# Running sums by one long scan a step, and a count table read four values at a time

## The chip, the cores and the metric

The kernel runs on one core of a Trainium2 chip. The metric is the device time of one execution in microseconds (us). Five engines work side by side, each with its own instruction queue: TensorE (PE in the rows; PEld is its weight load), VectorE (DVE), ScalarE (ACT), GpSimd (POOL) and SyncE (SP, which here only issues DMAs). They meet at semaphores. Before the change the median of three runs is 4738.73 us (4714.69 to 4740.76).

## The reference

The program is a graph network of four layers over 6,250 nodes with 64 features and 200,000 edges, sorted by their target node `dst`. Only the first layer has weights per edge, and most of the time goes there and into counting edges:

```python
src_h = h[src]
se = jnp.concatenate([src_h, eh], axis=-1)
msg = jax.nn.leaky_relu(se @ W_msg, NEG_SLOPE).reshape(E, H, d)
q = (jnp.concatenate([qrh, qeh], axis=-1) @ W_q / temp).reshape(E, H, d)
k = (se @ W_k).reshape(E, H, d)
att = jnp.sum(q * k, axis=-1)
m = jax.ops.segment_max(att, dst, num_segments=N)
e = jnp.exp(att - jax.lax.stop_gradient(m)[dst])
denom = jax.ops.segment_sum(e, dst, num_segments=N)
alpha = e / denom[dst]
agg = jax.ops.segment_sum(alpha[..., None] * msg, dst, num_segments=N)
```

The other three layers (a degree-normalized sum over three hops, one more sum over edges, and a mean in both directions) are products of the node features with a matrix of edge counts between node pairs. Each layer ends in a layer norm.

## The kernel before

**Edges and counts (0 to 3045 us).** The edges lie in 125 rows (partitions) of 1,600. A loop of 50 passes over a ring of four handles 8 edges per row at a time. GpSimd gathers the projections of the source nodes (L447), TensorE multiplies the edge features (L1247, L1248), VectorE forms message and score (L665 to L673), SyncE stores the messages in HBM, 65 columns wide (64 features and a one for the denominator). Beside it, TensorE builds the table of counts: `meet` (L1253) multiplies one-hot lists that VectorE wrote in `mark` (L676), eight products (meets) at a time, and adds them into one of four PSUM banks. A bank holds one pair of windows of four target nodes. When all meets of a pair are through, ScalarE takes the bank out (L1032) and clears it (L1037) in `catch` (L1020), 16 pairs to a block of 128 nodes, 49 blocks in all. Between the pairs it does one piece of work on the block before (`after`, L1043: 14 conversions of 128x896 values at L1067 and L1079, seven transposing DMAs at L1053, two stores). TensorE may begin the next pair in a bank only when ScalarE has counted `free` up (L1266).

How many meets a pair needs is data: the number stands in a table `done_need` in SBUF. ScalarE reads the 16 numbers of a block into registers at the block's start (L1024) and waits for each before its pair (L1031). As the edges are dense at low node numbers and thin at high ones, blocks follow each other slowly at first and quickly at the end.

**Weights.** When the last group is through, VectorE scans the scores for the largest of each node (L718 to L728), and ScalarE takes the exponent (L1106).

**Running sums (3078 to 3645 us).** The sum over a node's edges is taken from running sums along each row of 1,600 edges. A scan gives value = keep * value before + message, where `keep_on` is 0 at an edge where a new node begins. The messages come back from HBM in 20 runs of 80 edges (`RUN`) through a ring of four buffers `seg`, each [125, 80, 65]. SyncE loads a run (L374), GpSimd multiplies it by the weights (L482), VectorE scans it in 65 instructions, one for each column, with elements 65 apart, in place, each beginning with the last value of the run before (L750), ScalarE's queue stores it (L1114), and the buffer is free for the load of the run four later (L372). The store of a run waits until the next run is scanned (L1112), as that one reads its last values.

**Afterwards.** When all is stored, GpSimd gathers 49 times 128 rows of sums, one per node (L487), VectorE adds what came in from the row before (L823), and the hops over the counts follow (L1328, L1341) to the end.

## Time and profile before

| | us |
|---|---|
| median of three runs | 4738.73 (4714.69 to 4740.76) |
| the profiled execution | 4705.1 |
| its span, first to last instruction | 4703.3 |
| PE busy | 3603.6 |
| POOL busy | 2580.2 |
| DVE busy | 2259.2 |
| ACT busy | 1448.6 |

The engines run in parallel, so the busy times sum to more than the span, and no one of them says what an edit is worth. The stage has to be looked at: until 3045 us TensorE is nearly always busy, from 3100 to 3622 us VectorE is, and from 3830 us on it is TensorE again. The share of the first stage that the change touches is the time in which TensorE waits for ScalarE there.

### The profile page before, as it was taken

Reading aid. Unit: us, or ns where it says so; the run is one execution under the profiler, and the core shown is the slowest. Engines: PE = TensorE matmul, PEld = TensorE weight load, DVE = VectorE, ACT = ScalarE, POOL = GpSimd, SP = SyncE. Lnnn points to the kernel's source line nnn. Section 1 sums busy time; section 2 is a strip of 40 time slices with the busy share of each in tenths; the row PEclk is TensorE's granted clock in tenths of the full one; section 3 lists DMA queues with packets and bytes.
Section 4 is the critical chain, followed back from the end, with each engine's and each line's share of the span. In section 5 each row is a group of like instructions: output and inputs, shape, how many; then the busy total and the mean of one; then the engine's idle time right before and its main releaser. Section 6 shows DMA issues by size and latency. Waiting matters only on the chain. (4 is left out here: it accounts for less than half of the span.)

```text
span 4703.3 us, 76533 instructions
## 1 busy us (share of the span) xinstructions
PE 3603.6 (77%) x24515; PEld 2895.5 (62%) x24516; DVE 2259.2 (48%) x4413; ACT 1448.6 (31%) x2398; POOL 2580.2 (55%) x2001
## 2 busy tenths in 40 slices
PE   2199999999999999999988888800001348999998
PEld 2167777777767677666666666500001248999998
DVE  7344444444444444444444444579998161133213
ACT  0000234444445555656565656600000000000000
POOL 4788888888887777777777667445342400000000
PEclk9755555555555555555555555555555569999999
DMA  5144777889999899999998999757665137888885
GB/s 120 45 113 118 144 179 179 190 188 192 201 205 198 217 206 209 216 203 216 206 213 195 205 202 213 174 145 212 195 191 169 55 106 253 291 294 291 294 283 186
DMA packets 966893, 906.72 MB, mean 193 GB/s; under 512 B 754019, under 2 KB 841091, under 8 KB 961679
## 3 DMA queue, kind: packets, MB, share of 16 engines
q1 hardware_dynamic: 151339, 504.40, 36.1%
q10 hardware_dynamic: 681500, 288.90, 29.3%
q0 software_dynamic: 133904, 111.19, 11.3%
q8 instruction: 123, 2.02, 0.2%
q14 instruction: 27, 0.22, 0.0%
HBM read 556.83 MB, written 266.98 MB: 175 GB/s over the span
## 5 line engine op out<-in xcount | busy, mean ns | idle before, releaser
L447 POOL DMA_INDIRECT rows_mem<-node_projections,gidx x1600 | 2082.1, 1301 | 477.7 <-issue 460.8
L1247 PE MATMUL ps<-w_edge,feats 64*125 64x128 f32 x3200 | 1258.4, 495 | 60.0 <-DVE rows_mem L668 57.9
L1248 PE MATMUL ps<-wq,feats 128*125 128x64 f32 x3200 | 1088.4, 442 | 0.0
L1248 PEld LDWEIGHTS ps<-wq,feats 128*125 128x125 f32 x3200 | 788.4, 308 | 362.1 <-issue 362.1
L1247 PEld LDWEIGHTS ps<-w_edge,feats 64*125 64x125 f32 x3200 | 784.6, 304 | 323.8 <-issue 167.7
L665 DVE TENSOR_TENSOR rows_mem<-ps,rows_mem 125x256 f32<-125x256 f32 x400 | 169.7, 424 | 1484.4 <-PE ps L1248 1086.0
L1032 ACT ACTIVATE count_mem<-ps,sixteen 128x392 f16<-128x392 f32 x784 | 452.6, 577 | 1267.6 <-PE ps L1267 919.1
L1267 PE MATMUL ps<-count_mem 128*128 128x196 f16 x3136 | 600.3, 367 | 146.4 <-ACT ps L1037 131.8
L1267 PEld LDWEIGHTS ps<-count_mem 128*128 128x128 f16 x3136 | 468.9, 154 | 208.1 <-issue 170.3
L750 DVE TENSOR_TENSOR_SCAN seg<-keep_on,seg 125x80 f32<-125x80 f32 x1300 | 499.1, 462 | 34.9 <-POOL seg L482 31.5
L1328 PE MATMUL ps<-mem_a,ring 128*128 128x128 f16 (+1 forms) x7203 | 411.1, 220 | 67.0 <-DVE mem_a L871 67.0
L1328 PEld LDWEIGHTS ps<-mem_a,ring 128*128 128x128 fp8e4 x7203 | 410.7, 98 | 67.1 <-issue 67.1
L1037 ACT ACTIVATE ps<-ps 128x392 f32<-128x392 f32 x784 | 380.0, 485 | 160.7 <-issue 104.1
L1286 PE MATMUL ps<-ident,seg 125*65 125x125 f32 x1 | 0.5, 473 | 557.7 <-DVEq L763 557.7
L1079 ACT ACTIVATE count_mem<-count_mem,sixteen 128x896 fp8e4<-128x896 f16 x343 | 354.5, 1035 | 118.8 <-issue 115.4
L681 DVE TENSOR_TENSOR count_mem<-turned_lists,key_no 128x1568 f16<-128x1568 f16 x392 | 378.9, 967 | 23.4 <-PE ps L1267 23.3
L482 POOL TENSOR_TENSOR seg<-seg,mem_a 125x5200 f32<-125x5200 f32 x20 | 231.3, 11569 | 270.2 <-DMA seg<-messages 270.1
L1067 ACT ACTIVATE count_mem<-count_mem,sixteen 128x896 fp8e4<-128x896 f16 x343 | 355.2, 1036 | 53.6 <-issue 52.5
L1286 PEld LDWEIGHTS ps<-ident,seg 125*65 125x65 f32 x1 | 0.2, 185 | 557.8 <-DVEq L763 557.8
L896 DVE SCALAR_TENSOR_TENSOR node_mem<-ps,node_mem 128x192 f32<-128x192 f32 (+2 forms) x70 | 29.9, 434 | 569.2 <-ACT node_mem L1138 569.2
L1328 PE MATMUL ps<-xs_next,ring 128*128 128x128 f16 x4802 | 274.4, 220 | 6.7 <-issue 6.7
L1328 PEld LDWEIGHTS ps<-xs_next,ring 128*128 128x128 fp8e4 x4802 | 273.9, 98 | 7.1 <-issue 7.1
(226 smaller groups left out, 2173.9 us busy)
## 6 DMA issues: line engine op xcount, KB each, us to landing
ring<-capped_counts SPq DMA_DIRECT2D x245, 784.0 KB, 4.6
feats<-in_edge_q SPq DMA_DIRECT2D x200, 500.0 KB, 6.4
counts_to_turn<-count_mem ACTq DMA_DIRECT2D x49, 1568.0 KB
feats<-in_edge_k SPq DMA_DIRECT2D x200, 250.0 KB, 4.3
messages<-msg_mem SPq DMA_DIRECT2D x200, 227.5 KB
seg<-messages SPq DMA_DIRECT2D x20, 2275.0 KB
running_sums<-seg ACTq DMA_DIRECT2D x20, 2275.0 KB
capped_counts_turned<-count_mem ACTq DMA_DIRECT2D x49, 784.0 KB
```

The costliest lines, as they stand in the source:

```text
L447: gp.indirect_dma_start(gat[:, u, j, :], None, table, bass.IndirectOffsetOnAxis(ap=gidx[:, u, j:j + 1], axis=0), bounds_check=last_node, o ...
L482: gp.tensor_tensor(seg[:, u, :, :], seg[:, u, :, :], exp_w[:, bass.ds((RING * i + u) * RUN, RUN)].unsqueeze(2).to_broadcast([ROWS, RUN, MS ...
L681: ins = v.tensor_tensor(one_hot[:, s, :, :, :], values[:, bass.ds(o * OCT, OCT)].rearrange("p (q k) -> p q k", k=2).unsqueeze(2).to_broadc ...
L750: ins = v.tensor_tensor_scan(seg[:, u, :, c], keep_on[:, bass.ds(g * RUN, RUN)], seg[:, u, :, c], 0.0 if first else seg[:, (u - 1) % RING, ...
L1032: sc.activation(caught[:, s, :, nodes], held.rearrange("p (n h) -> p h n", h=BLOCKS), ACT.Copy if raw else ACT.Relu, **({} if raw else dic ...
L1037: sc.activation(held, held, ACT.Copy, scale=0.0).then_inc(to.free, 1)
L1067: ins = sc.activation(capped_t[:, cols], caught[:, cols], ACT.Relu, bias=sixteen[:, 0:1], scale=-1.0, saturate=False)
L1079: ins = sc.activation(capped_c[:, cols], turned[:, cols], ACT.Relu, bias=sixteen[:, 0:1], scale=-1.0, saturate=False)
L1247: pe.matmul(o[:, 0:2 * DIM], kf[h * DIM:(h + 1) * DIM, u, c * ROWS:(c + 1) * ROWS], w_edge[h * DIM:(h + 1) * DIM, :], start=True, stop=True)
L1248: m = pe.matmul(o[:, 2 * DIM:3 * DIM], qf[:, u, t * ROWS:(t + 1) * ROWS], wq[:, :], start=True, stop=True)
L1267: pe.matmul(windows[:, bass.ds(places[q], KEYS)], in_lane[:, s, q // 2, :, q % 2], in_key[:, s, q // 2, :, q % 2], start=False, stop=False ...
L1328: m = pe.matmul(tile_of(stage, s, width), slot[:, j, s * LANES:(s + 1) * LANES], xs[k % 2][:, b0 + j, 0:width], start=(lot == 0 and j == 0 ...
```

## The change

Two parts that have nothing to do with each other.

**The running sums** go in 40 runs of 40 edges. GpSimd's multiplication goes; VectorE multiplies (the new L755), and writes the product column by column into `by_col` [125, 2, 65, 40], so that one scan of 2,600 elements takes the place of 65 of 80. At the first edge of each column the scan must not go on from the end of the column before, so `keep_on` is copied out there into `keep_first` and set to zero, and one small instruction over 65 elements adds keep_first times the last value of the run before (L760). The scan needs `keep_on` for all 65 columns: ScalarE spreads it into `keep_cols` (`spread_keep`, L1124). ScalarE also copies the sums back into the layout of edges (`sums_by_row`, L1127) into the buffer `seg`, from where it stores them. GpSimd does nothing in this stage now.

**The table** `done_need` is read by ScalarE four values at a time, before the pairs 0, 4, 8 and 12 of a block, in place of 16 before pair 0.

```diff
--- before.py
+++ after.py
@@ -33,7 +33,7 @@
 RING = 4
 SUB = 40
 SUBS = COLS // SUB
-RUN = 80
+RUN = 40
 RUNS = COLS // RUN
@@ -188,6 +188,9 @@
         sb = allocator(ph)
         seg = sb("seg", [ROWS, RING, RUN, MSGW], F32)
         keep_on = sb("keep_on", [ROWS, COLS], F32)
+        by_col = sb("by_col", [ROWS, 2, MSGW, RUN], F32)
+        keep_cols = sb("keep_cols", [ROWS, 2, MSGW, RUN], F32)
+        keep_first = sb("keep_first", [ROWS, RUNS], F32)
         row_keep = sb("row_keep", [ROWS, 1], F32)
         row_diag = sb("row_diag", [ROWS, ROWS], F32)
         tail_t = sb("tail_t", [MSGW, 2, ROWS], F32)
@@ -254,8 +257,8 @@
         search_v, search_pe, lists_out, steps_in = sem("search_v"), sem("search_pe"), sem("lists_out"), sem("steps_in")
         seg_in = [sem(f"seg_in{u}") for u in range(RING)]
         seg_out = [sem(f"seg_out{u}") for u in range(RING)]
-        weighed, scanned, node_listed, into_pe, ends_in = (
-            sem("weighed"), sem("scanned"), sem("node_listed"), sem("into_pe"), sem("ends_in"))
+        weighed, carried, keep_ready, keep_spread, by_row, scanned, node_listed, into_pe, ends_in = (
+            sem("weighed"), sem("carried"), sem("keep_ready"), sem("keep_spread"), sem("by_row"), sem("scanned"), sem("node_listed"), sem("into_pe"), sem("ends_in"))
         nt_ready, nt_t, nt_copied, nt_mm, nt_out = (
             sem("nt_ready"), sem("nt_t"), sem("nt_copied"), sem("nt_mm"), sem("nt_out"))
         class Count:
@@ -475,14 +478,9 @@
             for u in range(RING):
                 gp.wait_ge(msg_out[u], BOTH * ITERS)
             gp.iota(node_of[:, :], [[1, PADDED]], base=0, channel_multiplier=0, allow_small_or_imprecise_dtypes=True).then_inc(node_listed, 1)
-            gp.wait_ge(exp_done, 2)
-            with gp.Fori(0, RUNS // RING) as i:
-                for u in range(RING):
-                    gp.wait_ge(seg_in[u], BOTH * (i + 1))
-                    gp.tensor_tensor(seg[:, u, :, :], seg[:, u, :, :],
-                                     exp_w[:, bass.ds((RING * i + u) * RUN, RUN)].unsqueeze(2).to_broadcast([ROWS, RUN, MSGW]), ALU.mult).then_inc(weighed, 1)
             for u in range(RING):
                 gp.wait_ge(seg_out[u], BOTH * (RUNS // RING))
+            gp.wait_ge(line_pe, 5)
             for b in range(BLOCKS):
                 gp.indirect_dma_start(agg[:, b, :], None, sums, bass.IndirectOffsetOnAxis(ap=last_i[:, b:b + 1], axis=0),
                                       bounds_check=last_edge, oob_is_err=False).then_inc(ends_in, 16)
@@ -741,18 +739,33 @@
             v.wait_ge(node_listed, 1)
             step(v.tensor_scalar(node_of[:, :], node_of[:, :], row_first[:, 0:1], None, ALU.is_equal))
 
-            def run_sums(i, u, first=False):
+            run_firsts = keep_on[:, :].rearrange("p (g t) -> p g t", t=RUN)[:, :, 0]
+            step(v.tensor_copy(keep_first[:, :], run_firsts))
+            settled()
+            step(v.memset(run_firsts, 0.0))
+            settled()
+            v.nop().then_inc(keep_ready, 1)
+
+            def run_sums(i, u, first=False, second=False):
                 g = RING * i + u
+                w = u % 2
+                v.wait_ge(seg_in[u], BOTH * (i + 1))
+                if not (first or second):
+                    v.wait_ge(by_row, g - 1)
+                v.tensor_tensor(by_col[:, w, :, :], seg[:, u, :, :].rearrange("p t c -> p c t"),
+                                exp_w[:, bass.ds(g * RUN, RUN)].unsqueeze(1).to_broadcast([ROWS, MSGW, RUN]), ALU.mult).then_inc(weighed, 1)
                 v.wait_ge(weighed, g + 1)
                 if not first:
                     v.wait_ge(scanned, g)
-                for c in range(MSGW):
-                    ins = v.tensor_tensor_scan(seg[:, u, :, c], keep_on[:, bass.ds(g * RUN, RUN)], seg[:, u, :, c],
-                                               0.0 if first else seg[:, (u - 1) % RING, RUN - 1, c:c + 1], ALU.mult, ALU.add)
-                ins.then_inc(scanned, 1)
+                    v.scalar_tensor_tensor(by_col[:, w, :, 0], by_col[:, 1 - w, :, RUN - 1], keep_first[:, bass.ds(g, 1)],
+                                           by_col[:, w, :, 0], ALU.mult, ALU.add).then_inc(carried, 1)
+                    v.wait_ge(carried, g)
+                v.wait_ge(keep_spread, g + 1)
+                column = by_col[:, w, :, :].rearrange("p c t -> p (c t)")
+                v.tensor_tensor_scan(column, keep_cols[:, w, :, :].rearrange("p c t -> p (c t)"), column, 0.0, ALU.mult, ALU.add).then_inc(scanned, 1)
 
             for u in range(RING):
-                run_sums(0, u, first=(u == 0))
+                run_sums(0, u, first=(u == 0), second=(u == 1))
             with v.Fori(1, RUNS // RING) as i:
                 for u in range(RING):
                     run_sums(i, u)
@@ -769,7 +782,7 @@
             settled()
             v.nop().then_inc(line_v, 1)
             v.wait_ge(line_pe, 6)
-            step(v.tensor_scalar(into[:, :], ps[0:ROWS, 2, 0:MSGW], keep_on[:, 0:1], ends_here[:, 0:1], ALU.mult, ALU.mult))
+            step(v.tensor_scalar(into[:, :], ps[0:ROWS, 2, 0:MSGW], keep_first[:, 0:1], ends_here[:, 0:1], ALU.mult, ALU.mult))
             settled()
             v.nop().then_inc(line_v, 1)
 
@@ -1021,14 +1034,15 @@
 
                 caught, turned, _, _, capped_t, capped_c = views
                 before = caught[:, 1 - s, :, :].rearrange("p h c -> p (h c)")
-                _, needs = nc.values_load_multi_w_load_instructions(
-                    bass.at_runtime_partition(done_need[0:1, :], b // (LANES // BLOCK_PAIRS))[:, bass.ds((b % (LANES // BLOCK_PAIRS)) * BLOCK_PAIRS, BLOCK_PAIRS)],
-                    engines=[mybir.EngineType.Activation], min_val=CREDIT + 1, max_val=OCTS * OCT + CREDIT)
                 for j in range(BLOCK_PAIRS):
+                    if j % BANKS == 0:
+                        _, needs = nc.values_load_multi_w_load_instructions(
+                            bass.at_runtime_partition(done_need[0:1, :], b // (LANES // BLOCK_PAIRS))[:, bass.ds((b % (LANES // BLOCK_PAIRS)) * BLOCK_PAIRS + j, BANKS)],
+                            engines=[mybir.EngineType.Activation], min_val=CREDIT + 1, max_val=OCTS * OCT + CREDIT)
                     bank = j % BANKS
                     held = ps[:, bank, 0:PAIR]
                     nodes = slice(j * 2 * WIN, (j + 1) * 2 * WIN)
-                    sc.wait_ge(to.met, needs[j])
+                    sc.wait_ge(to.met, needs[j % BANKS])
                     sc.activation(caught[:, s, :, nodes], held.rearrange("p (n h) -> p h n", h=BLOCKS), ACT.Copy if raw else ACT.Relu,
                                   **({} if raw else dict(bias=sixteen[:, 0:1], scale=-1.0))).then_inc(to.caught, 1)
                     if not first:
@@ -1106,13 +1120,31 @@
             sc.activation(exp_w, seg_f, ACT.Exp).then_inc(exp_done, 2)
 
 
-            with sc.Fori(0, RUNS // RING) as i:
+            def spread_keep(g, w):
+                sc.activation(keep_cols[:, w, :, :], keep_on[:, bass.ds(g * RUN, RUN)].unsqueeze(1).to_broadcast([ROWS, MSGW, RUN]), ACT.Copy).then_inc(keep_spread, 1)
+
+            def sums_by_row(g, u):
+                sc.activation(seg[:, u, :, :], by_col[:, u % 2, :, :].rearrange("p c t -> p t c"), ACT.Copy).then_inc(by_row, 1)
+                sc.wait_ge(by_row, g + 1)
+                for rows in ROW_PARTS:
+                    sc.dma_start(sum_rows[rows, bass.ds(g * RUN, RUN), :].rearrange("p t c -> p (t c)"),
+                                 seg[rows, u, :, :].rearrange("p t c -> p (t c)")).then_inc(seg_out[u], 16)
+
+            sc.wait_ge(keep_ready, 1)
+            spread_keep(0, 0)
+            spread_keep(1, 1)
+            with sc.Fori(0, RUNS // RING - 1) as i:
                 for u in range(RING):
                     g = RING * i + u
-                    sc.wait_ge(scanned, g + 2)
-                    for rows in ROW_PARTS:
-                        sc.dma_start(sum_rows[rows, bass.ds(g * RUN, RUN), :].rearrange("p t c -> p (t c)"),
-                                     seg[rows, u, :, :].rearrange("p t c -> p (t c)")).then_inc(seg_out[u], 16)
+                    sc.wait_ge(scanned, g + 1)
+                    spread_keep(g + 2, u % 2)
+                    sums_by_row(g, u)
+            for u in range(RING):
+                g = RUNS - RING + u
+                sc.wait_ge(scanned, g + 1)
+                if g + 2 < RUNS:
+                    spread_keep(g + 2, u % 2)
+                sums_by_row(g, u)
 
 
             def product_copies(k, part):
@@ -1283,7 +1315,7 @@
                 pe.transpose(ps[0:ROWS, 2, 0:1], line_c[:, k:k + ROWS], ident[0:1, 0:1]).then_inc(line_pe, 1)
 
             pe.wait_ge(line_v, 5)
-            pe.transpose(ps[0:MSGW, 0, 0:ROWS], seg[:, RING - 1, RUN - 1, :], ident[0:ROWS, 0:ROWS])
+            pe.transpose(ps[0:MSGW, 0, 0:ROWS], by_col[:, (RUNS - 1) % 2, :, RUN - 1], ident[0:ROWS, 0:ROWS])
             pe.matmul(ps[0:MSGW, 1, 0:ROWS], ones[0:ROWS, 0:MSGW], row_diag[:, :], start=True, stop=True).then_inc(line_pe, 1)
             pe.wait_ge(line_v, 6)
             pe.transpose(ps[0:ROWS, 2, 0:MSGW], into_t[:, 0:ROWS], ident[0:MSGW, 0:MSGW]).then_inc(line_pe, 1)
```

On ScalarE, at the start of a block inside the loop over blocks (`done_need` is the table; an ISA row is an instruction on registers or semaphores; the ACTIVATE with `sixteen` takes a bank out, the one on 128x896 is a conversion, the one `ps<-ps` clears the bank). Before:

```order
L1024 ISA
L1024 TENSOR_LOAD done_need
L1024 ISA x32
L1032 ACTIVATE count_mem<-ps,sixteen 128x49x8
L1064 REGISTER_ALU
L1067 ACTIVATE count_mem<-count_mem,sixteen 128x896
L1036 REGISTER_ALU
L1037 ACTIVATE ps<-ps 128x392
```

And with the change, from the clearing of the fourth bank on, where before no read stood:

```order
L1051 ACTIVATE ps<-ps 128x392
L1039 ISA
L1039 TENSOR_LOAD done_need
L1039 ISA x8
L1046 ACTIVATE count_mem<-ps,sixteen 128x49x8
L1067 DMA_TRANSPOSE count_mem<-counts_to_turn 128x896
```

A read with 8 register instructions stands there now, and again before pairs 8 and 12; the one at the block's start has 8 in place of 32.

On VectorE, where the running sums begin (`mem_a` holds the weights; order names a scan SCALAR_TENSOR_TENSOR). Before, from the last step ahead of it:

```order
L742 TENSOR_SCALAR node_of<-node_of,row_first 125x6272
L750 SCALAR_TENSOR_TENSOR seg<-keep_on,seg 125x80 x260
L756 UNCONDITIONAL_BRANCH
L756 ISA
L750 ISA
L750 SCALAR_TENSOR_TENSOR seg<-keep_on,seg 125x80 x65
```

Now:

```order
L740 TENSOR_SCALAR node_of<-node_of,row_first 125x6272
L743 COPY keep_first<-keep_on 125x40
L745 MEMSET keep_on 125x40
L755 TENSOR_TENSOR by_col<-seg,mem_a 125x2600
L765 SCALAR_TENSOR_TENSOR by_col<-keep_cols,by_col 125x2600
L755 TENSOR_TENSOR by_col<-seg,mem_a 125x2600
L760 SCALAR_TENSOR_TENSOR by_col<-by_col,keep_first 125x65
L765 SCALAR_TENSOR_TENSOR by_col<-keep_cols,by_col 125x2600
```

Three instructions a run of 40 edges stand where 65 a run of 80 stood.

On ScalarE in the same stage, one step of the loop before, which is two stores alone:

```order
L1114 ISA
L1114 DMA running_sums<-seg 112x5200
L1114 ISA
L1114 DMA running_sums<-seg 13x5200
```

and now:

```order
L1124 ACTIVATE keep_cols<-keep_on 125x2600
L1127 ACTIVATE seg<-by_col 125x2600
L1130 ISA
L1130 DMA running_sums<-seg 112x2600
L1130 ISA
L1130 DMA running_sums<-seg 13x2600
```

Two passes over 2,600 elements now stand between the end of a scan and the store of its run; each store is half as large.

## Rows read from the trace of the kernel before

**Rows 1.** TensorE's granted clock in 40 equal slices of the span, in tenths of full speed.

```profile
PEclk9755555555555555555555555555555569999999
```

**Rows 2.** Two stretches of the first stage: length, busy time of each engine, clock.

```profile
core 0: us, PE busy (x) PEld busy (x) DVE busy (x) ACT busy (x) POOL busy (x), PEclk, DMA share, GB/s
300.00:600.00 300.00, 296.12 (x1076) 221.53 (x1076) 144.54 (x269) 44.47 (x75) 247.21 (x205) 0.50 0.53 128
...
2700.00:3040.00 340.00, 298.17 (x1076) 220.09 (x1076) 144.97 (x267) 207.58 (x340) 220.04 (x185) 0.50 0.93 198
```

**Rows 3.** Waits of ScalarE over the span: who waited for whom, us, times, longest.

```profile
ACT count_mem L1032 <- issue: 348.2, 42, 9.4
```

**Rows 4.** Waits of TensorE over the span.

```profile
PE ps L1267 <- ACT ps L1037: 131.8, 64, 9.2
```

**Rows 5.** Waits in the last stretch of the first stage, 2600 to 3060 us.

```profile
ACT count_mem L1032 <- PE ps L1267: 51.4, 32, 9.1
PE ps L1267 <- ACT ps L1037: 50.6, 18, 9.2
```

**Rows 6.** ScalarE between two blocks: start, us, engine, line, [idle before <-releaser].

```profile
2535.11 0.48 ACT L1037 ACTIVATE ps<-ps 128x392 f32<-128x392 f32 x1 [0.87 <-ACT count_mem L1079]
2535.62 0.39 ACTq L1041 DMA_DIRECT2D counts_to_turn<-count_mem  x1
2543.95 0.59 ACT L1032 ACTIVATE count_mem<-ps,sixteen 128x392 f16<-128x392 f32 x1 [8.36 <-issue]
```

**Rows 7.** TensorE at the same time.

```profile
2545.98 0.83 PE L1267 MATMUL ps<-count_mem 128*128 128x196 f16 x4 [6.52 <-ACT ps L1037]
```

**Rows 8.** The chain of waits where one table value is read: start, us, what.

```profile
3976.42 5.03 issue
```

**Rows 9.** VectorE's last step ahead of the sums.

```profile
3084.69 3.49 DVE L742 TENSOR_SCALAR node_of<-node_of,row_first 125x6272 f32<-125x6272 f32 x1
```

**Rows 10.** VectorE in the sums, from their first run on.

```profile
3101.99 14.21 DVE L750 TENSOR_TENSOR_SCAN seg<-keep_on,seg 125x80 f32<-125x80 f32 x65 [13.81 <-POOL seg L482]
...
3232.21 26.36 DVE L750 TENSOR_TENSOR_SCAN seg<-keep_on,seg 125x80 f32<-125x80 f32 x65 [0.21 <-DVE seg L750]
```

**Rows 11.** One scan of VectorE in a later run.

```profile
3444.75 8.71 DVE L750 TENSOR_TENSOR_SCAN seg<-keep_on,seg 125x80 f32<-125x80 f32 x1 [0.21 <-DVE seg L750]
```

**Rows 12.** GpSimd's multiplications in the sums.

```profile
3093.05 8.90 POOL L482 TENSOR_TENSOR seg<-seg,mem_a 125x5200 f32<-125x5200 f32 x1 [8.40 <-DMA seg<-messages]
...
3442.62 10.66 POOL L482 TENSOR_TENSOR seg<-seg,mem_a 125x5200 f32<-125x5200 f32 x1 [15.91 <-DMA seg<-messages]
```

**Rows 13.** VectorE in the last run of the sums, and what follows.

```profile
3604.15 18.02 DVE L750 TENSOR_TENSOR_SCAN seg<-keep_on,seg 125x80 f32<-125x80 f32 x65 [0.21 <-DVE seg L750]
...
3645.00 1.06 POOL L487 DMA_INDIRECT agg<-running_sums,last_i  x1 [58.89 <-DMA running_sums<-seg]
```

**Rows 14.** DMA queues, 3078 to 3640 us: packets, MB, share of 16 engines.

```profile
q1 hardware_dynamic: 3080, 52.00, 37.6%
q10 hardware_dynamic: 3049, 51.69, 27.9%
```

**Rows 15.** DMA, 3078.4 to 3118 us, when only loads run.

```profile
DMA packets 517, 8.94 MB, mean 226 GB/s; under 512 B 87, under 2 KB 87, under 8 KB 87
```

**Rows 16.** A store, issued on ScalarE's queue.

```profile
3418.13 0.81 ACTq L1114 DMA_DIRECT2D running_sums<-seg  x2
```

**Rows 17.** The load into the same buffer, issued by SyncE.

```profile
3428.82 0.82 SPq L374 DMA_DIRECT2D seg<-messages  x2
```

**Rows 18.** VectorE by shape: busy us, mean ns of one.

```profile
L718 DVE TENSOR_TENSOR_SCAN feats<-mem_c 125x1600 f32<-125x1600 f32 x1 | 3.5, 3491 | 0.0
...
L728 DVE TENSOR_TENSOR feats<-mem_c,feats 125x1600 f32<-125x1600 f32 x1 | 1.8, 1824 | 0.0
...
L827 DVE TENSOR_SCALAR den<-agg 128x49 f32<-128x49 f32 x1 | 0.2, 205 | 0.0
```

**Rows 19.** ScalarE: the exponent of 1,600 values, ahead of the sums.

```profile
3076.83 1.54 ACT L1106 ACTIVATE mem_a<-feats 125x1600 f32<-125x1600 f32 x1 [4.04 <-DMA capped_counts<-count_mem]
```

## The prediction

> **What bounds the kernel now.** I read the table of stretches first, then the waits, then the order of time in the two places that the change touches.
>
> In the first stage TensorE is the bound: it is busy for 296.12 of 300 us at the beginning [rows 2]. Its granted clock is 0.5, which is the level of 1.2 GHz, from the third slice to the thirty-second [rows 1], so nothing here waits for it to change. At the end of the stage it is busy for only 298.17 of 340 us [rows 2]. Where that time goes is a wait for ScalarE to clear a bank: 131.8 us over the stage in 64 waits, the longest 9.2 us [rows 4]. Its cause can be seen in one place: ScalarE ends a block at 2535.6, and its next operation begins at 2543.95 after 8.36 us in which it waits for nothing but its own queue, where 16 table values are read [rows 6]. TensorE stands still for 6.52 us of that [rows 7]. There are 42 such gaps, 348.2 us together, 8.3 each [rows 3].
>
> In the stage of the running sums VectorE is the bound, but not by its own work. The first run has 65 scans in 14.21 us [rows 10], the last has 65 in 18.02 [rows 13] (it begins each from a value in memory, the first does not), and a run in the middle has the same 65 in 26.36 [rows 10]. The 8.3 us between are one scan: it starts at 3444.75 and lasts 8.71 us, and ends where GpSimd's multiplication ends (3442.62 plus 10.66) [rows 11, 12]. While the one reads SBUF, the other stands. So of 26.6 us a run, about 18 are scans and 8.5 are GpSimd in VectorE's way.
>
> DMA is the second resource there. Loads take 37.6% and stores 27.9% of the 16 engines' time over the 562 us looked at, 65.5% together [rows 14]. A change that makes VectorE a third faster uses that up.
>
> **The table.** For 16 values 7.9 us pass (8.36 less the issue of a store, 0.39, [rows 6]). Four values cost a quarter of it, 2.0 us, if the price is all per value. Per block the same 16 are read, so ScalarE's work stays the same, but no gap is longer than about 2.9 us (2.0 and the stores). TensorE's lead took up 8.36 - 6.52 = 1.8 us, so of the 6.52 about 1.1 are left: 83% goes. Up to 2600 us I apply that to 131.8 - 50.6 = 81.2 us [rows 4, 5]: 67 us. After 2600 us another limit comes first: ScalarE has only 51.4 us in which it waits for TensorE [rows 5], so it is itself 89% full, and TensorE cannot gain more than that. There I take a third of it, 18 us, as each read also has a fixed part that is now paid four times. Sum: 85 us gained.
>
> The trace shows no fixed part alone. From below it is 0. From above: where one value is read and a branch follows, 5.03 us pass [rows 8]. I take a value near the lower end, as nearly all of the 5.03 can be the branch and what stands behind it, and if the fixed part were 5 then 16 values of 8 us would be nearly free. At 5 us ScalarE would have 4 reads of 5.2 instead of one of 7.9 in each of 49 blocks, 13 us more; with the last 30 blocks at ScalarE's limit that is up to 390 us, less the 220 us or so that it is idle there: a loss of 170. The Trainium skill (DMA: Bandwidth & Descriptors, Latency and other measured facts) gives a floor of about 600 ns for such a read; by it three more reads cost ScalarE 1.8 us a block, and the gain would shrink to about 75 us.
>
> **The sums, VectorE.** Per run of 40 edges, with 2,600 elements:
> - the multiplication: 1,600 elements take 1.824 us, so 2,600 take 2.96 [rows 18];
> - the small instruction over 65: 49 take 0.205, so 0.22 [rows 18];
> - the scan: 1,600 take 3.491, so 2,600 take 5.67 [rows 18];
> - three waits for its own results, about 0.1 together.
>
> That is 8.95 us, 358 for 40 runs, against 26.57 for two of them before. Nothing of GpSimd stands in its way any more.
>
> The multiplication reads `seg` with elements 65 apart. The row for such a read is L827: 49 elements in 205 ns, no more than an elementwise pass of that size should take [rows 18]; and the scans before, which read and write 65 apart, take 14.21/65 = 0.219 us, which is 80 elements at the rate of the long contiguous scan (0.175) and 0.044 for starting. So I take no surcharge. Upper end: three times as long. The Trainium skill (SBUF — State Buffer, Door 1: The DMA port swizzle) says that strided accesses which leave a 16-byte line each time pay a penalty; by that rule 260 bytes from one element to the next would cost extra here. These two rows speak against it for VectorE; what it would mean is the third rival.
>
> **The sums, ScalarE.** Two passes: 1,600 elements take 1.54 us, so 2,600 take 2.50 [rows 19]; twice is 5.0, the issue of two stores 0.8 [rows 16], waits 0.2: 6.0 us a run, hidden beside VectorE's 8.95. If that cover were gone it would be the limit at 6.0. It does lie in the loop of each buffer: scan over, 5.2 us of ScalarE, store, load, and the buffer has to be full again three runs later.
>
> **The sums, DMA.** A store of a run of 80 takes from 3418.13 to the load's issue at 3428.82, 10.7 us [rows 16, 17], the load to 3442.62, 13.8 us [rows 12, 17]. With about 2.3 us fixed in each, half the bytes take 6.5 and 8.05. The loop is then 5.2 + 6.5 + 8.05 + 8.95 = 28.7 us for four buffers, 7.2 a run, if nobody shares. They do share: the engines' own time is 37.6% of 561.6 us / 40 = 5.28 for a load, 27.9% or 3.92 for a store [rows 14], 9.2 a run if never idle. This is more than VectorE's 8.95. Loads alone ran at 226 GB/s [rows 15]. I take 95% use: **9.7 us a run**, DMA and VectorE nearly level, VectorE waiting for loads. Ends: 8.95 (VectorE alone, when the two directions overlap better than their shares say) and 12 (rows half as long cost more per byte).
>
> **Start and end.** The exponent ends at 3078.4 [rows 19]. VectorE is through with its own preparation at 3088.2 [rows 9]; the copy and the clearing of keep_on add 0.4; the first load of half a run lands by 3086.5, and the first spread of keep_on runs beside the multiplication. So VectorE begins at 3088.6, where it was 3101.99 behind a load and GpSimd's 8.90 [rows 10, 12]. 40 runs of 9.7 end at 3476.6. Then ScalarE's last copy 2.5, and the last store behind the one before it, 9: the gathers begin at 3488, where it was 3645.00 [rows 13]. Before, two stores of 80 edges stood there. **157 us gained.**
>
> **Sum.** 4705.1 (the profiled execution; its span is 1.8 less) - 157 - 85 = 4463. The median of the runs lies 33.6 us above the profiled execution; with the same distance the forecast is 4738.7 - 242 = **4497 us**. Nothing after the gathers changes.
>
> **Rivals.**
> 1. *DMA is slower in small pieces.* 12 us a run in place of 9.7: 92 us less gained, 4589. For it: loads alone reach only 226 GB/s with every engine taken [rows 15]. Against: the pieces stay above 10 KB.
> 2. *The table gains nothing.* ScalarE's total in the late blocks is the limit, not the burst, and each read has a fixed part of 1.5 us or more: 85 us less, 4582. For it: 51.4 us of slack [rows 5]. With rival 1: 4674.
> 3. *Strided reads slow VectorE*, on the other side. From 8.2 us for the multiplication (2.8 times 2.96) a run takes 14.1 and the stage is as long as before. At four times it is 11.8 + 0.22 + 5.67 + 0.1 = 17.8 a run, 712 us in place of 388: 324 more, and even with the table's gain 4821. Against it: rows 18 and rows 10, as above.
> 4. *Both better.* VectorE sets 8.95 us a run (30 us more) and the table gives 115 (30 more): 4437.
> 5. *The table's read costs 5 us fixed.* 170 lost in place of 85 gained: 4752, within 1% of before.
>
> **Chances.** Forecast 0.50, rival 1 0.17, rival 2 0.13, rival 4 0.13, rival 3 0.04, rival 5 0.03. The range 4420 to 4610 holds the forecast, rivals 1, 2 and 4 and leaves out 1 and 2 together, 3 and 5. A measurement can tell about 1%, 47 us, from no change: faster by more than that in the forecast and rivals 1, 2, 4, 0.93; within it 0.03; slower 0.04.
>
> **What would show it.** Right: VectorE's scan of 2,600 elements at 5.7 us and the multiplication at 3.0; 9 to 10 us from scan to scan; VectorE's idle time in the stage ended by the loads; DMA share near 0.95; GpSimd's gathers at about 400 us after VectorE begins; in the first stage gaps of 2 to 3 us on ScalarE, four a block, and TensorE's wait for banks well under 60 us. Wrong: a multiplication well over 3.0 us (rival 3), the wait for loads over 2 us a run (rival 1), TensorE's wait unchanged with ScalarE never idle (rival 2). If ScalarE's copy of 2,600 elements takes over 5 us, its own step of 8.5 and the buffers' loop become the limit and the forecast is wrong in the same direction as rival 1.

## The result, and the profile after

The changed kernel takes 4555.8 us (median of four runs, 4549.51 to 4568.26), against 4739.74 for the kernel before in its four runs: a ratio of 0.9617, with a 95% interval of 0.9565 to 0.9669. That is 184 us gained, where 242 were forecast; the time lies in the range.

The profiled execution has a span of 4555.9 us. The two stages, as stretches of it (columns as in [rows 2]):

```profile
2700.00:3005.00 305.00, 284.47 (x1022) 209.48 (x1021) 136.87 (x252) 199.00 (x324) 206.10 (x174) 0.50 1.00 209
3052.00:3480.00 428.00, 0.00 (x0) 0.00 (x0) 421.56 (x120) 295.30 (x79) 0.00 (x0) 0.50 0.76 232
```

In the first, TensorE is busy for 93% where it was for 88% [rows 2]. In the second, VectorE is never idle for long (421.56 of 428 us), GpSimd has nothing to do, and DMA stands at 0.76, so it is not the limit. The granted clock is 0.50 in both, as before. The level of 0.50 (1.2 GHz) costs nothing that the rows of the first stage show. In the profiled execution of `act_weights`, an experiment below that has the changed kernel's first stage, the recorded clock is 1.00 (2.4 GHz), and over 300 to 600 us TensorE does as much in as much busy time as at 0.50 (296.12 us, x1076, in [rows 2]):

```profile
300.00:600.00 300.00, 296.02 (x1073) 221.35 (x1073) 143.94 (x267) 44.57 (x75) 246.99 (x206) 1.00 0.51 128
```

A matmul of the edge features takes 495 ns on average in that stretch at either level.

**The sums.** VectorE in order of time, one run of 40 edges and the start of the next (start, us, engine, line, operation):

```profile
3203.87 4.83 DVE L755 TENSOR_TENSOR by_col<-seg,mem_a 125x2600 f32<-125x2600 f32 x1
3208.84 0.35 DVE L760 SCALAR_TENSOR_TENSOR by_col<-by_col,keep_first 125x65 f32<-125x65 f32 x1
3209.22 5.57 DVE L765 TENSOR_TENSOR_SCAN by_col<-keep_cols,by_col 125x2600 f32<-125x2600 f32 x1
3214.72 4.83 DVE L755 TENSOR_TENSOR by_col<-seg,mem_a 125x2600 f32<-125x2600 f32 x1
```

A run takes 3214.72 - 3203.87 = 10.85 us. The scan is what was forecast (5.57 against 5.67), the multiplication is not: 4.83 against 2.96. ScalarE beside it:

```profile
3204.09 2.37 ACT L1124 ACTIVATE keep_cols<-keep_on 125x2600 f32 x1 [3.33 <-DVE by_col L765]
3206.36 5.25 ACT L1127 ACTIVATE seg<-by_col 125x2600 f32<-125x2600 f32 x1
3211.78 2.10 ACTq L1130 DMA_DIRECT2D running_sums<-seg  x2
```

The spread of `keep_on`, which reads and writes in order, is 2.37 us; the copy back over as many elements, which reads 160 bytes apart, is 5.25. ScalarE waits for the scan at the end (3.33 us), so it is not the bound. The stage ends here:

```profile
3486.10 5.26 ACT L1127 ACTIVATE seg<-by_col 125x2600 f32<-125x2600 f32 x1 [5.59 <-DVE by_col L765]
3498.23 1.02 POOL L485 DMA_INDIRECT agg<-running_sums,last_i  x1 [449.58 <-DMA running_sums<-seg]
```

The exponent ends at 3042.3, so from there to the gathers it is 455.9 us, where it was 566.6 (3078.4 to 3645.00, [rows 13, 19]).

**The table.** ScalarE at a block's start, as in [rows 6]:

```profile
2522.50 0.39 ACTq L1055 DMA_DIRECT2D counts_to_turn<-count_mem  x1
2525.13 0.59 ACT L1046 ACTIVATE count_mem<-ps,sixteen 128x392 f16<-128x392 f32 x1 [2.65 <-issue]
```

The gap is 2.65 us here in place of 8.36. It is the shortest of its kind: the 24 such gaps have a median of 2.92, as forecast (2.9), where the 42 of before had 8.3. TensorE's waits over the span, as in [rows 4], and ScalarE's:

```profile
PE ps L1299 <- ACT ps L1051: 72.1, 49, 6.7
PE ps L1299 <- issue: 34.4, 38, 2.5
...
ACT count_mem L1081 <- issue: 152.5, 82, 7.1
ACT count_mem L1093 <- issue: 143.4, 84, 6.6
ACT count_mem L1046 <- issue: 142.5, 119, 3.5
```

And before, beside rows 3 and 4:

```profile
PE ps L1267 <- issue: 14.6, 20, 2.0
...
ACT count_mem L1079 <- issue: 115.4, 81, 7.5
ACT count_mem L1067 <- issue: 52.5, 74, 7.3
```

The wait for a bank fell from 131.8 to 72.1 us, but the one put down to issue rose from 14.6 to 34.4, so the two together fell by 40, from 146.4 to 106.5. ScalarE's gaps before it takes a bank out went from 348.2 [rows 3] to 142.5. The idle time before the first conversions of the block before went up from 52.5 to 152.5 (L1067, now L1081), that before the last ones from 115.4 to 143.4 (L1079, now L1093): a part of the time that a short read frees is spent waiting somewhere else.

### The profile page after: what moved, and what is told of

It is laid out like the page before. It is cut to its first block, busy times and chain, and to the rows that moved or that the text cites. A ratio compares the mean times of both kernels' runs of the same rounds, so it can differ in the third digit from the quotient of the medians.

```text
span 4555.9 us, 76135 instructions
## 1 busy us (share of the span) xinstructions
PE 3606.0 (79%) x24515; PEld 2895.1 (64%) x24516; DVE 2187.2 (48%) x3234; ACT 1759.1 (39%) x2478; POOL 2343.4 (51%) x1981
## 4 chain that ended last, share of the span: by engine, by line
PE 46%; POOL 17%; issue 10%; DMA 9%; DVE 9%; ACT 5%; ACTq 4%; SPq 0%; POOLq 0%; DVEq 0%
PE ps L1360 15%; POOL rows_mem L450 13%; PE ps L1279 11%; PE ps L1280 10%; PE ps L1299 5%; DMA counts_to_turn<-count_mem 4%; DMA count_mem<-counts_to_turn 3%; DVE by_col L755 3%; PE ps L1373 3%; DVE by_col L765 2%; POOL msg_mem L460 2%; ACTq L1067 2%; ACT seg L1127 1%; POOL agg L485 1%; ACT ps L1051 1%
## 5 line engine op out<-in xcount | busy, mean ns | idle before, releaser
L1299 PE MATMUL ps<-count_mem 128*128 128x196 f16 x3136 | 598.7, 366 | 107.1 <-ACT ps L1051 72.1
L1299 PEld LDWEIGHTS ps<-count_mem 128*128 128x128 f16 x3136 | 463.3, 152 | 172.2 <-issue 133.2
L1093 ACT ACTIVATE count_mem<-count_mem,sixteen 128x896 fp8e4<-128x896 f16 x343 | 354.4, 1035 | 172.4 <-issue 143.4
L1081 ACT ACTIVATE count_mem<-count_mem,sixteen 128x896 fp8e4<-128x896 f16 x343 | 354.8, 1035 | 153.7 <-issue 152.5
L485 POOL DMA_INDIRECT agg<-running_sums,last_i x49 | 48.9, 997 | 464.2 <-DMA running_sums<-seg 449.6
L1170 ACT ACTIVATE node_mem<-ps 128x192 f32<-128x192 f32 (+2 forms) x70 | 24.6, 395 | 648.5 <-PE ps L1360 589.2
```

Source lines behind the costliest of these rows:

```text
L1081: ins = sc.activation(capped_t[:, cols], caught[:, cols], ACT.Relu, bias=sixteen[:, 0:1], scale=-1.0, saturate=False)
L1093: ins = sc.activation(capped_c[:, cols], turned[:, cols], ACT.Relu, bias=sixteen[:, 0:1], scale=-1.0, saturate=False)
L1299: pe.matmul(windows[:, bass.ds(places[q], KEYS)], in_lane[:, s, q // 2, :, q % 2], in_key[:, s, q // 2, :, q % 2], start=False, stop=False ...
```

## The experiments

Each kernel ran beside the kernel before, on the same chip. Times are medians of four; those of the kernel before were 4726 to 4735. The changed kernel itself was measured on another occasion, so a difference of some 15 us from it is not clear of noise; the 95% interval of its own ratio is some 25 us to either side.

### Each part alone

`sums_only` is the changed kernel with the read of 16 values restored, `table_only` the kernel before with the read in fours. The edit is one hunk of the diff shown ahead, taken back or made alone.

> The running sums as changed, the table read 16 values at a time as before. By the two profiles the stage of the sums went from 566.6 to 455.9 us and the first stage became 36 us shorter. If the two parts are independent, this kernel is 111 us below the kernel before (ratio 0.977), TensorE waits 131 us for banks again, and the stage of the sums takes 456 us. Rival: the first stage is shorter for another reason than the table (the layout of memory, another order of DMAs); then this kernel is 147 us below the kernel before.

> The table read four values at a time, the running sums as before. Independent parts: 36 us below the kernel before (ratio 0.992), stage of the sums 567 us. Rival: no gain beyond 10 us.

sums_only: 4626.16 us, ratio 0.9777 (0.9739 to 0.9814). table_only: 4663.64, ratio 0.9851 (0.9822 to 0.9880). So the sums are worth 109 us and the table 71, together 180 of the 184. The sums came as expected, and the rival of 147 us did not. The table is worth twice what the two profiles had said: the profiled execution of the kernel before, 4705.1 us, had been quicker than any of its other runs (4714.69 at least). In the profile of sums_only the exponent starts at 3098.2, in that of the kernel before at 3076.83, with the same code ahead of it; with the table in fours it starts at 3020.97 in table_only and 3040.8 in the changed kernel. The length of the first stage differs by some 20 us between profiles, and a part that acts there can't be weighed by one pair of them. The stage of the sums has no such spread: from the exponent's end to the gathers it is 566.6 and 566.7 us in the two kernels with the old sums, 455.9 and 456.0 in the two with the new ones.

### What the distance between elements costs

`stride_on_write` turns the multiplication around: it reads in memory order and writes 160 bytes apart.

```diff
-v.tensor_tensor(by_col[:, w, :, :], seg[:, u, :, :].rearrange("p t c -> p c t"),
-    exp_w[...].unsqueeze(1).to_broadcast([ROWS, MSGW, RUN]), ALU.mult)
+v.tensor_tensor(by_col[:, w, :, :].rearrange("p c t -> p t c"), seg[:, u, :, :],
+    exp_w[...].unsqueeze(2).to_broadcast([ROWS, RUN, MSGW]), ALU.mult)
```

> VectorE's multiplication reads seg in its own order (contiguous) and writes by_col with elements 160 bytes apart, in place of reading 260 bytes apart and writing contiguously. Theory: a distance costs on the reading side alone. Then the multiplication takes 2.9 us in place of 4.85, VectorE's step 8.9 in place of 10.86, and the sums run at 9.3 us a run, where DMA (9.2 by the shares of before) becomes the limit: 60 us below the changed kernel, about 4495. Rival: a distance costs on either side: 4.85 us stay and the time stays within 5 us of the changed kernel.

`both_writes` does the same with ScalarE's copy back as well, writing 260 bytes apart:

```diff
-sc.activation(seg[:, u, :, :], by_col[:, u % 2, :, :].rearrange("p c t -> p t c"), ACT.Copy)
+sc.activation(seg[:, u, :, :].rearrange("p t c -> p c t"), by_col[:, u % 2, :, :], ACT.Copy)
```

> As stride_on_write, and ScalarE's copy back reads by_col contiguously and writes seg 260 bytes apart. Theory of the reading side: the copy takes 2.4 us in place of 5.25, the loop of a buffer is 2.9 us shorter; as DMA is the limit, the time is that of stride_on_write or up to 10 us less. Rival, cost on either side: copy stays at 5.2 us, time within 5 us of the changed kernel.

They took 4571.04 and 4564.18 us; neither is faster than the changed kernel. From the exponent's end to the gathers both are 14 us longer (469.6 and 469.4). Groups by line and shape in both_writes (busy us, mean ns):

```profile
L755 DVE TENSOR_TENSOR by_col<-seg,mem_a 125x2600 f32<-125x2600 f32 x40 | 207.8, 5195 | 0.2 <-DVE keep_on L745 0.2
L1127 ACT ACTIVATE seg<-by_col 125x2600 f32<-125x2600 f32 x40 | 195.4, 4885 | 10.3 <-DVE by_col L765 10.3
```

The multiplication went up to 5.20 us, the copy down to 4.89. The theory of the reading side falls: a distance costs on either side. Whether the small differences come from the side or from the distance is open, as both changed together; by distance, the passes at 160 bytes are 5.20 (VectorE) and 5.25 (ScalarE), those at 260 bytes 4.85 and 4.89.

`no_turn` leaves the turning of rows into columns out. Both passes run over the same number of elements in memory order, with the same operands; its sums are of other elements.

```diff
-v.tensor_tensor(by_col[:, w, :, :], seg[:, u, :, :].rearrange("p t c -> p c t"), ...
+v.tensor_tensor(by_col[:, w, :, :], seg[:, u, :, :].rearrange("p t c -> p (t c)").rearrange("p (c t) -> p c t", t=RUN), ...
-sc.activation(seg[:, u, :, :], by_col[:, u % 2, :, :].rearrange("p c t -> p t c"), ACT.Copy)
+sc.activation(seg[:, u, :, :].rearrange("p t c -> p (t c)"), by_col[:, u % 2, :, :].rearrange("p c t -> p (c t)"), ACT.Copy)
```

> The changed kernel without the turning of rows into columns: VectorE's multiplication and ScalarE's copy back run over the same 2,600 elements in memory order on both sides, everything else stays (the sums that come out are of other elements; the turning is left out). Theory: the distance between elements is the whole difference between 4.85 and the forecast 2.96 us; then the multiplication takes 2.9 to 3.0, the copy 2.4, VectorE's step 8.9. What then sets the pace is the second question. If DMA at 9.2 of engine time a run is the limit as the prediction said, 9.2 to 9.8 us a run, 45 to 65 us below the changed kernel; if VectorE stays the bound, 8.95 and 75 us below. Rival: the multiplication with two operands in SBUF and a repeated one is slow at this size by itself, and 4.85 stays.

4471.12 us, ratio 0.9455 (0.9421 to 0.9488), 85 below the changed kernel. Its groups:

```profile
L765 DVE TENSOR_TENSOR_SCAN by_col<-keep_cols,by_col 125x2600 f32<-125x2600 f32 x40 | 223.0, 5574 | 1.4
L755 DVE TENSOR_TENSOR by_col<-seg,mem_a 125x2600 f32<-125x2600 f32 x40 | 114.1, 2851 | 8.8 <-DMA seg<-messages 8.0 <-DVE keep_on L745 0.2
L1127 ACT ACTIVATE seg<-by_col 125x2600 f32<-125x2600 f32 x40 | 94.2, 2354 | 10.9 <-DVE by_col L765 10.9
```

The multiplication is 2.85 us and the copy 2.35 as soon as neighbours in the stream are neighbours in memory. That settles the first question: the distance is the whole difference, 2.0 us a run, 80 in all. It answers the second as well. Two runs in the middle take 9.01 and 8.87 us here (3199.07 to 3208.08 and on to 3216.95), the 40 of them 9.09 on average, and VectorE waits for loads for 8.0 us in the whole stage, which is 383 us in place of 456. DMA from 3050 to 3420 us:

```profile
DMA packets 11939, 100.66 MB, mean 272 GB/s; under 512 B 2262, under 2 KB 2262, under 8 KB 2262
## 3 DMA queue, kind: packets, MB, share of 16 engines
q1 hardware_dynamic: 5778, 48.63, 49.8%
q10 hardware_dynamic: 6160, 52.00, 39.5%
```

At 89.3% of the engines' time it moves 272 GB/s, so full use would be 305 by this estimate, where the rows of before give 103.7 MB in 561.6 us at 65.5%, or 282 [rows 14]. The pieces of half the size were not dearer. Nor does the price hang on the pace. In the middle of the stage the changed kernel moves 240 GB/s at 78.8% (3100 to 3430 us; 305 at full use) and `no_turn` 286 at 93.3% (3100 to 3380; 306). What goes with the price is GpSimd: the two kernels in which it multiplies come to 283 (before) and 286 (`table_only`), and two below with runs of 80 and without its multiplication to 300 (`act_weights`) and 309 (`split_weights`). Why is not shown.

### The table: how long a read may be

`eight` and `two` change the number read at once in the changed kernel (`if j % 8 == 0` or `j % 2 == 0`, with as many values). `read_twice` does each read of four twice.

> The changed kernel with the table read eight values at a time. A burst of 4.0 us twice a block. If the length of a burst is what costs, the time lies between four values (4556) and sixteen (sums_only, 4626): about 4575. Rival: four pairs' lead covers 4 us too: within 8 us of the changed kernel.

> The changed kernel with the table read two values at a time, eight reads of 1.0 us a block plus a fixed part each. If a read has no fixed part and bursts of 2.1 us are covered already: within 8 us of the changed kernel. If the fixed part is 0.6 us, ScalarE has 2.4 us a block more, 118 us in all, and by the slope that read_twice gave (96 us of time for 412 us of ScalarE's) some 25 us are lost.

> The changed kernel with each read of four table values done twice. Measures the price of a read and what ScalarE's time is worth. If a read costs 2.1 us and ScalarE is at its limit in the late blocks, 8.4 us more a block cost about 150 to 250 us in all (the last 25 to 30 blocks); if ScalarE has slack, under 80 us. The gap at a block's start grows from 2.65 to 4.7 us if the price is all per value and read.

| values at once | us |
|---|---|
| 16 (sums_only) | 4626.16 |
| 8 | 4554.71 |
| 4 (changed kernel) | 4555.8 |
| 2 | 4553.02 |
| 4, each twice | 4651.73 |

From 8 down nothing changes, as the rival said of `eight`, though the gap at a block's start is 1.7 times that of the changed kernel (a median of 4.84 us of 31 gaps, against 2.92). TensorE's waits for a bank and by issue agree: 107.8 us together in `eight`, 106.5 in the changed kernel. In `eight`:

```profile
2579.89 0.39 ACTq L1055 DMA_DIRECT2D counts_to_turn<-count_mem  x1
2584.97 0.59 ACT L1046 ACTIVATE count_mem<-ps,sixteen 128x392 f16<-128x392 f32 x1 [5.12 <-issue]
```

So the gain lies in breaking the 8 us in two; it doesn't grow with shorter reads. With two at a time no time is lost, but the gap is not shorter than with four either: 20 gaps with a median of 3.3 us. The medians for 16, 8 and 4 values (8.3, 4.84, 2.92) lie near a line of 0.45 us a value with some 1.2 us at none, of which 0.39 is the store's issue. By this estimate up to 0.8 us may be fixed, and the time does not show it.

The doubled reads cost 96 us, which lies between the two expectations. They do not add the same to each block. From one block to the next the gap at the start changes between two sizes:

```profile
2544.69 0.59 ACT L1047 ACTIVATE count_mem<-ps,sixteen 128x392 f16<-128x392 f32 x1 [9.95 <-issue]
...
2589.10 0.59 ACT L1047 ACTIVATE count_mem<-ps,sixteen 128x392 f16<-128x392 f32 x1 [4.71 <-issue]
```

The second was expected, the first, in every other block from the third on, was not, and why it is twice as long is not shown. ScalarE's gaps before it takes a bank out are 452.0 us in all, where they were 142.5. So 310 us more of them cost 96, not quite a third of their length. TensorE's wait for banks rises to 175.7.

### The table: where the rest went

`turn6` shifts a block's seven transposing DMAs from pair 4 to pair 6 in the changed kernel, `turn6_16` in the kernel before:

```diff
-CAP_AT, TURN_AT = 9, 4
+CAP_AT, TURN_AT = 9, 6
```

> The changed kernel with the transposing DMAs of a block issued from pair 6 on in place of pair 4. Theory: the long read at a block's start hid the way of the block's store through HBM (15 us to landing); with short reads ScalarE gets to pair 4 before it has landed and waits there, and that ate most of the gain. Then ScalarE's idle time before the conversions (152 and 143 us in the changed kernel, 53 and 115 before) falls by 60 us or more and the time is 20 to 40 us below the changed kernel, about 4525. Rival: ScalarE's own work and issues are the limit; then the wait moves to the conversions from pair 9 on and the time stays within 10 us.

> The kernel before with the same shift to pair 6 and nothing else. Theory: the read of 16 values hides the store's way, so there is little to gain: within 12 us of the kernel before. Rival: the wait for the store is there in both kernels, and this one gains 20 us or more too.

turn6 took 4570.26 us, 14 above the changed kernel and not clear of it; turn6_16 4784.72, ratio 1.0107 (1.0042 to 1.0172), 58 slower than the kernel before. Both expectations missed, though in turn6 the rival's mechanism came: the wait moved to the conversions from pair 9 on. ScalarE's waits in turn6:

```profile
ACT count_mem L1093 <- issue: 191.5, 152, 10.6
...
ACT count_mem L1093 <- DMA count_mem<-counts_to_turn: 61.4, 42, 8.4
...
ACT count_mem L1081 <- issue: 23.1, 24, 5.3
```

The wait at L1081, in the pairs in which the transposing DMAs used to be issued, did go (152.5 to 23.1). It had been in the main for the block's store to land, which takes a median of 15 us in the changed kernel. The order of time says the same: from the issue of the store to the first transposing DMA a median of 15.5 us passes in the kernel before and 15.2 in the changed kernel, but ScalarE stands idle just ahead of its next operation for 25.0 us in 49 blocks in the one and 128.2 in the other (the issue itself, 1.2 us a block, can be part of either). A short read brings ScalarE to that point sooner, and the store lands no sooner.

The conversions from pair 9 on (L1093) now have 252.9 us of idle time ahead of them (191.5 and 61.4) in place of 172.2 (143.4, and 28.8 of waits for the transposes). Only the 61.4 is put down to the transposes' landing. Four of the seven conversions now stand right behind the issue of a transposing DMA, where it was two, and such an issue takes ScalarE's queue 1.2 us each time; the rest was not split further. In turn6_16 the first transposing DMA goes out 19.6 us after the store where it was 15.5, though there had been next to no wait to save, and TensorE's wait for banks goes from 131.8 to 220.3 us. So a later start only moves the idle time to the end of the chain of store, transposes and conversions. How much of the remaining 106 us of TensorE's waits this chain holds was not measured: a version with a shorter chain was not built.

### Other ways out of GpSimd's multiplication

`act_weights` keeps the runs of 80 and the 65 scans in place. ScalarE multiplies, one instruction for each edge, and SyncE issues the stores as well.

```diff
+for t in range(RUN):
+    ins = sc.activation(seg[:, u, t, :], seg[:, u, t, :], ACT.Copy, scale=weights[:, u % 2, t:t + 1])
...
+v.tensor_copy(ends_of[:, u % 2, :], seg[:, u, RUN - 1, :]).then_inc(scanned, 1)
```

> Another way out of GpSimd's multiplication: runs of 80 and the 65 scans in place as before, but ScalarE multiplies, one instruction of 65 elements for each of the 80 edges with the edge's weight as scale, SyncE issues the stores as well, and the last values are copied out (0.2 us) so that a buffer is stored right after its scan. Table read four at a time. If the theory holds that 8.4 of 26.6 us a run of 80 were VectorE standing behind GpSimd, VectorE's run takes 18.4 us, 368 in all; with 31 us to fill and 14 at the end the stage takes about 413 us against 456 in the changed kernel: 40 us below it, about 4515. Rival: ScalarE's 80 small instructions take over 0.23 us each and set 19 to 22 us a run; then between 4525 and 4590. Or DMA limits at 18.4 us a run of 80 (9.2 a run of 40): then about the same as the first.

4549.24 us, 7 below the changed kernel and not clear of it: the rival of its expectations. The stage is 453.3 us against 455.9. Its order of time, one run:

```profile
3299.88 18.04 DVE L756 TENSOR_TENSOR_SCAN seg<-keep_on,ends_of,seg 125x80 f32<-125x80 f32 x65 [1.23 <-ACT seg L1126]
3304.31 0.27 ACT L1122 ACTIVATE weights<-mem_a 125x80 f32 x1 [4.57 <-issue]
3304.70 19.28 ACT L1126 ACTIVATE seg<-seg,weights 125x65 f32<-125x65 f32 x80
...
3324.12 18.03 DVE L756 TENSOR_TENSOR_SCAN seg<-keep_on,ends_of,seg 125x80 f32<-125x80 f32 x65 [5.96 <-ACT seg L1126]
```

The same 65 scans that took 26.36 us beside GpSimd [rows 10] take 18.04 with nobody on GpSimd, in the middle of the stage. ScalarE's 80 instructions take 19.28 us and set the pace, with 4.57 us more once in each pass of the loop over four runs.

`split_weights` gives VectorE the last 8 of the 80 edges in one instruction.

```diff
+v.tensor_tensor(seg[:, u, ON_ACT:RUN, :], seg[:, u, ON_ACT:RUN, :], exp_w[...].unsqueeze(2).to_broadcast([ROWS, RUN - ON_ACT, MSGW]), ALU.mult)
...
-for t in range(RUN):
+for t in range(ON_ACT):   # 72
```

> As act_weights, where ScalarE set the pace with 80 instructions of 241 ns (21.4 us from run to run of 80, VectorE waiting 46 us in all): ScalarE takes 72 of the 80 edges, VectorE multiplies the other 8 in one contiguous instruction (520 elements, about 0.65 us) ahead of its scans. ScalarE 17.9 us, VectorE 18.04 + 0.2 + 0.65 + waits = 19.0. About 19.5 us a run, 38 us less than act_weights: about 4512, below both kernels by more than 35. Rival: the store and load of a buffer (25 us together) and ScalarE's start of each loop pass (4.6 us) hold the pace at 21: then within 10 us of act_weights.

4522.63 us, ratio 0.9573 (0.9540 to 0.9606), 33 below the changed kernel, and 30 to 32 below `eight` and `two`, which have the changed kernel's sums and ran on the same occasion. The stage is 424.1 us against 455.9. So it beats both kernels; 4512 was expected.

```profile
3314.05 0.70 DVE L754 TENSOR_TENSOR seg<-seg,mem_a 125x520 f32<-125x520 f32 x1
3314.89 18.02 DVE L761 TENSOR_TENSOR_SCAN seg<-keep_on,ends_of,seg 125x80 f32<-125x80 f32 x65
3326.68 17.38 ACT L1131 ACTIVATE seg<-seg,weights 125x65 f32<-125x65 f32 x72 [1.92 <-DMA seg<-messages]
3333.07 0.70 DVE L754 TENSOR_TENSOR seg<-seg,mem_a 125x520 f32<-125x520 f32 x1
```

A run of 80 takes 3333.07 - 3314.05 = 19.0 us, or 9.5 for 40 edges against 10.85. It reads and writes 260 bytes apart too, but only in scans.

## Why the prediction was right, and where it missed

**What bounds the kernel.** Right for the sums: act_weights shows the 8.3 us a run that VectorE lost to GpSimd (26.36 against 18.04). The Trainium skill (SBUF — State Buffer, Who interferes with whom) says that a VectorE instruction with two inputs in SBUF contends with a GpSimd instruction that reads SBUF, over ports that are an exclusive lock. The scan of 8.71 us that ends with GpSimd's multiplication agrees [rows 11, 12]. The times also say when GpSimd gets in: its instruction is on record from 3442.62, VectorE's scans of the run before end at 3444.54, and from there to GpSimd's end at 3453.28 it is 8.74 us, about the 8.90 that a multiplication takes with nobody beside it [rows 12].

**The sums, VectorE: the step "So I take no surcharge" failed.** The multiplication was sized at 2.96 us; it measured 4.85 (mean of 40) and 2.85 without the distance. 1.9 us more in each of 40 runs is 76. The two rows it rested on could not decide the case. The surcharge measured is 0.77 ns an element, which is 0.04 us on a row of 49 elements that takes 0.205. And the 0.044 us that the old scans took beyond the contiguous rate was called a start; for 80 elements it is 0.55 ns each, so a part of it can be the distance. No run separates the two. The rule that speaks against this change had been weighed and set aside: the Trainium skill (SBUF — State Buffer, Door 1: The DMA port swizzle) has a penalty for each step out of a 16-byte line. The multiplication and the copy agree with it, on VectorE and ScalarE and for reads and writes, at a factor of 1.7 to 2.2. As a rival it had been drawn with a factor of 4 and a kernel slower than before; at the real one the change still gains. The rival's working had a slip as well: with 14.1 us a run the stage would be 19 us longer than before, and the run that leaves it as long is 13.6.

**The sums, ScalarE.** One pass is 2.37 us (2.50 forecast), the other 5.25 for the same reason as above. A copy of over 5 us had been named as a sign of a slower pace, with ScalarE's step of 8.5 as the limit. The sign came and the limit did not: 2.37, 5.25 and the issue of the stores make 8.4 us, and VectorE's 10.85 still covers them.

**The sums, DMA: the step "9.2 a run if never idle" was mis-sized.** A run moves 2.59 MB both ways together; at the 305 GB/s estimated for full use in the changed kernel and in no_turn that is 8.5 us, below VectorE's own 8.95. So VectorE would have been the bound even without the distance, as no_turn shows with 9.09 us a run and 8.0 us of waits for loads in 40 runs. The two errors went in opposite directions: 76 us too little for VectorE, 30 too much for DMA (9.7 against 8.95), which left 46: the stage was forecast at 409.6 us and took 455.9.

**Start and end.** VectorE's first multiplication comes 10.3 us after the exponent's end; forecast 10.2. From the last scan's end (3486.1) to the gathers it is 12.1 us; forecast 11.5. In this last term two misses cancel, a copy of 5.26 for 2.5 and 6.8 to the landing of the store for 9.

**The table: the step "83% goes" failed.** The whole was forecast at 85 us and measured 71 by table_only and 70 by sums_only against the changed kernel. The gap at a block's start came as forecast (2.92). But TensorE's wait for banks up to 2600 us, which was to fall by 83% of 81.2, fell to 45.0 in the changed kernel and 32.4 in table_only. It does not go in proportion to the length of the gap, since gaps of 4.8 and of 2.9 us are worth the same. What sets the floor is not shown; the chain of DMAs in a block is the candidate. Nor are there four gaps of 2 to 3 us a block: before the pairs 4, 8 and 12 the gaps by issue have medians of 0.8, 1.1 and 0.3 us.

**Sum.** 242 forecast, 184 measured. The stage of the sums fell short by 48 (157 against 109) and the table by 14; the two parts measured alone come to 180, so the last 4 are noise. That the time lies in the range is in part luck. Two sizes in the sums were wrong in opposite directions, and the upper part of the range was there for slower DMA and for a table without gain, neither of which came. The mechanism that did come, strided reads, had been given a chance of 0.04 and a time outside the range. Of the signs of being right, scan to scan was 10.85 us and not 9 to 10, the DMA share 0.76 and not 0.95, VectorE's waits were not ended by loads, and TensorE's wait for banks was 72.1 and not well under 60.

## To carry to other kernels

Before a pass is rewritten to run across the layout, price it at the distance it will have, from a pass of hundreds of elements at such a distance and of the same rate, here about 1 ns an element; a short row, or a scan that is slower by itself, can't show the surcharge. Where two engines stand in each other's way at SBUF, it can be enough to take one of them away, without a change of layout: here splitting the multiplication between ScalarE and VectorE beat the long scan by some 30 us. A long stall of a queue that feeds another engine is worth breaking in two; here a further split gained nothing.

## What the runs showed of the hardware

- Float passes over 2,600 elements: VectorE with two operands 2.85 us in memory order, 4.85 reading 260 bytes apart, 5.20 writing 160 bytes apart; ScalarE's copy 2.35 in memory order, 5.25 reading 160 bytes apart, 4.89 writing 260 bytes apart.
- One scan of 2,600 elements takes 5.57 us (2.14 ns an element); 65 scans of 80 elements, read and written 260 bytes apart, take 18.0 us (3.46 ns an element, 2.73 where the first value is a constant: 14.21 us [rows 10]). Beginning from a value in memory costs 0.06 us a scan; act_weights has the same two figures (14.22 and 18.03 us).
- Loads and stores of 1.3 MB in both directions at once moved 272 GB/s in the stage of no_turn at 89.3% of the engines' time; loads alone of twice the size had moved 226 at 100% [rows 15].
- On ScalarE's queue the issue of a transposing DMA takes 1.2 us (median of 342), that of the block's plain store 0.39.
- ScalarE's instruction over 65 elements with a scale from SBUF comes every 0.241 us (80 in 19.28).
- With the recorded granted clock at 1.00 in place of 0.50, matmuls of the first stage take the same time (495 ns for those of the edge features).
